# Three of the probability sums move from VectorE to GpSimd

**Profiler page.** How to read it: one execution, slowest core, us unless ns; L and a number is a source line. 1 busy time by engine, 2 the same in 40 slices (tenths; PEclk the granted TensorE clock), 3 DMA queues, 4 the chain that set the end, 5 groups by cost and what they waited for, 6 DMA issues and landing times.

```text
span 145.5 us, 2581 instructions; the slowest of 8 cores (144.2 to 145.5 us)
## 1 busy us (share of the span) xinstructions
PE 134.2 (92%) x830; PEld 113.7 (78%) x830; DVE 110.2 (76%) x281; ACT 73.0 (50%) x169; POOL 80.6 (55%) x87
## 2 busy tenths in 40 slices
PE   6978689999999999999999999999999999989920
PEld 2567459887889888888888999888888899969910
DVE  6286767998977857899969832969999721999783
ACT  3048734576652566452544516455635349827610
POOL 7403995859349828999854633467774661000260
PEclk9999999999999999999999999999999999999996
DMA  4989998930000000000000000000000000000001
GB/s 147 199 105 201 384 341 220 274 163 17 5 0 0 2 2 0 5 0 0 0 5 0 0 0 0 7 0 0 0 0 0 0 5 2 0 0 7 0 0 36
DMA packets 3625, 7.73 MB, mean 53 GB/s; under 512 B 790, under 2 KB 1308, under 8 KB 3612
## 3 DMA queue, kind: packets, MB, share of 16 engines
q1 hardware_dynamic: 3612, 7.57, 18.9%
HBM read 7.44 MB, written 0.13 MB: 52 GB/s over the span
## 4 chain that ended last, share of the span: by engine, by line
PE 75%; DVE 11%; DMA 7%; issue 2%; SPq 1%; ACT 1%; POOL 1%; DVEq 0%; ACTq 0%; POOLq 0%
DMA consts<-in_consts 7%; PE ps L955 6%; PE ps L967 6%; PE ps L957 5%; PE ps L956 5%; PE ps L958 5%; PE ps L980 5%; PE ps L983 5%; PE ps L981 5%; PE ps L930 5%; PE ps L1054 5%; PE ps L931 5%; PE ps L1016 3%; PE ps L1010 3%; PE ps L989 2%
## 5 line engine op out<-in xcount | busy, mean ns | idle before, releaser
L352 POOL TENSOR_TENSOR probs_lo<-probs,probs_hi 128x512 fp32r<-128x512 f32 (+3 forms) x40 | 47.8, 1195 | 34.3 <-ACT probs_hi L528 29.0
L524 ACT ACTIVATE probs<-ps 128x512 f32<-128x512 f32 (+3 forms) x40 | 21.4, 534 | 48.0 <-PE ps L967 48.0
L657 DVE TENSOR_TENSOR prob_sums<-prob_sums,probs 128x512 f32<-128x512 f32 (+3 forms) x33 | 30.6, 928 | 5.6 <-ACT probs L524 4.7
L528 ACT ACTIVATE probs_hi<-ps 128x512 fp32r<-128x512 f32 (+3 forms) x40 | 21.2, 530 | 0.0
L609 DVE TENSOR_REDUCE part_max<-ps 128x1 f32<-128x512 f32 x24 | 15.4, 685 | 6.0 <-PE ps L931 5.8
L980 PE MATMUL ps<-probs_hi,xr_hi 128*128 128x512 f32 (+3 forms) x40 | 16.1, 403 | 0.0
L930 PE MATMUL ps<-xt_hi,a_hi 128*128 128x512 f32 (+3 forms) x40 | 14.8, 376 | 1.0 <-DVE part_max L609 0.4
L955 PE MATMUL ps<-a_hi,xt_hi 128*128 128x512 f32 (+3 forms) x40 | 15.7, 393 | 0.0
L967 PE MATMUL ps<-q_hi_max,pos_lo 68*128 68x512 f32 (+6 forms) x40 | 15.3, 382 | 0.0
L957 PE MATMUL ps<-a_hi,xt_lo 128*128 128x512 f32 (+3 forms) x40 | 14.6, 366 | 0.0
L983 PE MATMUL ps<-probs_lo,xr_hi 128*128 128x512 f32 (+3 forms) x40 | 14.6, 366 | 0.0
(11 more groups left out here) (196 smaller groups left out, 287.9 us busy)
## 6 DMA issues: line engine op xcount, KB each, us to landing
keys<-in_keys SPq DMA_DIRECT2D x4, 512.0 KB, 10.2
w_ffn<-in_ew SPq DMA_DIRECT2D x2, 768.0 KB, 13.9
x_rows<-in_x_rows SPq DMA_DIRECT2D x4, 256.0 KB, 11.5
query_side<-in_query_side SPq DMA_DIRECT2D x1, 512.0 KB, 3.8
w_ffn<-in_aw SPq DMA_DIRECT2D x2, 256.0 KB, 9.2
wq_rest<-in_wq_rest SPq DMA_DIRECT2D x1, 256.0 KB, 4.1
wk<-in_wk SPq DMA_DIRECT2D x1, 256.0 KB, 5.2
gens<-in_gens SPq DMA_DIRECT2D x1, 256.0 KB, 12.5
```

What stands on the lines that cost most here:

```text
L352: pool.tensor_tensor(dst, src, high, ALU.subtract).then_inc(S[signal], 1)
L657: dve.tensor_tensor(sums, sums, new, ALU.add).then_inc(S["sums_added"], 1)
```

**Starting point.**

| | before |
|---|---|
| time, median of 3 runs | 147.33 us (147.33 to 149.17) |
| the profiled execution's own time | 147.23 us |
| its span (slowest core) | 145.5 us (all cores 144.2 to 145.5) |
| busy PE / PEld | 134.2 us (92%) / 113.7 us (78%) |
| busy DVE / ACT / POOL | 110.2 (76%) / 73.0 (50%) / 80.6 us (55%) |
| chain that ended last, by engine | PE 75%, DVE 11%, DMA 7% |
| sums on DVE (line 657) | 33 instructions, 30.6 us |
| subtractions on POOL (line 352) | 40 instructions, 47.8 us |

**Reference program.**

```python
# attention: 2048 tokens, 8 heads of 64, causal
scores = einsum('bhtd,bhsd->bhts', q, k) / sqrt(64)
scores = where(causal, scores, -inf)
probs = softmax(scores, axis=-1)      # exp of scores, divided by its sum over the keys
attn = einsum('bhts,bhsd->bhtd', probs, v)
x = layernorm(x + attn @ Wo)
# then a feed-forward block: a dense part, six experts with the best two chosen,
# four rotations by expm(gens[i]), a gate, and a second layernorm
```

**Modification.** After its subtraction of piece 6, 7 or 9, GpSimd waits until all earlier pieces are in the sums, adds `probs` of that piece to `prob_sums`, and signals. VectorE leaves these three additions out; its next one waits, as before, for the count of sums. Pieces 6 and 7 are 512 columns wide, piece 9 is 384. Data, types and values are the same.

```diff
+GPSIMD_ADDS = (6, 7, 9)
...
                 lower(probs_lo[:, n % PROB_BUFS, cols_of], probs[:, n % PROB_BUFS, cols_of], probs_hi[:, n % HIGH_BUFS, cols_of], "probs_low_ready")
+                if n in GPSIMD_ADDS:
+                    c = PIECES[n][0]
+                    pool.wait_ge(S["sums_added"], n)
+                    sums = by_head(prob_sums[:, c // PER_HALF, :, c % PER_HALF, :], n)
+                    pool.tensor_tensor(sums, sums, by_tile(probs[:, n % PROB_BUFS, :], n), ALU.add).then_inc(S["sums_added"], 1)
...
-                if n:
+                if n and n - 1 not in GPSIMD_ADDS:
                     add_sums(n - 1)
```

**Forecast.** TensorE was taken to set the pace from 36 to 50 us. Only piece 9 counted, 0.33 to perhaps 0.5 us, pieces 6 and 7 and GpSimd nothing: 147.33 - 0.4, or 146.9 us, range 146.4 to 147.7 us.

**Outcome.** The edit hardly moved the run time (-0.28%).

With the change the kernel takes 146.93 us (median of 21 runs, 146.51 to 147.64) against 147.48 us before (21 runs beside it). The ratio is 0.9972, with a 95% interval of 0.9960 to 0.9984: a gain of 0.41 us, clear of the noise, and under 2%. The ratio is that of the mean times (147.01 and 147.42 us), without the two runs before that took 149.17 and 149.38 us in a slower state of the chip, so it is nearer to 1 than that of the two medians.

A forecast was written before the change was run, and what follows sets the result against it.

The forecast's parts named there:

- the wait behind piece 9: VectorE's 1.00 us addition at 48.19 us delays the take-out TensorE's four transposes wait for; removal gains 0.33, perhaps 0.5 us.
- a short gap before them: TensorE's gap ahead of the four transposes, claimed to raise the 0.33 us gain to perhaps 0.5 us.
- Pieces 6 and 7 are worth nothing: Moving these VectorE additions gains nothing, since VectorE already idles 0.48 and 1.23 us for TensorE's scores after them.
- The price on GpSimd: Each addition on GpSimd was estimated at 1.3 to 1.6 us, from its subtraction of the same width at 1.29 us.
- the subtraction behind that of piece 9: GpSimd's next subtraction, pushed back by about 1 us because only 0.41 us is idle; claimed to cost nothing.
- an idle stretch of 2.33 us: GpSimd idle time of over 2 us, in which the addition of piece 6 was claimed to fit.
- The rival: GpSimd's strided addition takes over 3 us and slows VectorE, TensorE waits about 1 us: 148.3 us; no separate chance given.

**Why the prediction was right, and where it missed.**

The prediction was 146.9 us, and the kernel took 146.93 us (ratio to the kernel before 0.9972, a gain of 0.41 us). It was right for the reason it gave, the wait behind piece 9; it was wrong that moving piece 7 changes nothing.

**The main cause.** The gain is TensorE's wait for one result on VectorE. Before, VectorE made the addition of piece 9 (1.00 us) ahead of the take-out of a matrix exponential's product, and TensorE's next four transposes waited for that take-out. With only piece 9 moved to GpSimd the kernel gained nearly all (146.90 us, ratio 0.9976), and with all additions left on VectorE but that of piece 9 put behind the take-out it gained too (146.97 us, ratio 0.9983; the kernel before took 147.25 us beside both). The stretch of TensorE from its four transposes beside piece 6 to its first score matmul of piece 12 took 12.37 us before, 11.96 us in both of these, and 11.89 us with the change (medians of the eight cores). So the order on VectorE was the cost, and moving work to GpSimd was one way to change it.

**What of the addition counted.** The prediction took 0.33 us from the transposes (0.77 against 0.44 us) and a short gap before them, at most 0.5 us in all, though the addition takes 1.00 us. That held: with only piece 9 moved the transposes fell from 0.77 to 0.46 us, which is 0.31 us, and they start 0.12 us earlier in the stretch, together some 0.4 us. The take-out itself starts 1.1 us earlier with the change, and TensorE, busy with other work until then, can't use the rest. Behind this stretch all others kept their length within 0.03 us, so the gain reached the end, as predicted.

**Pieces 6 and 7 are worth nothing.** The prediction said so because VectorE already idled 0.48 and 1.23 us behind these two additions, waiting for TensorE's scores. True of piece 6 (alone: 147.27 us, as before, ratio 1.0002). Of piece 7 it missed, in two small ways. The piece was judged by VectorE's idle time alone, and not by what both engines do to each other next. Before, VectorE's additions of pieces 8 and 10 and GpSimd's subtractions of piece 8 and of the position table (`pos_lo`) were:

```profile
45.87 0.90 DVE L657 TENSOR_TENSOR prob_sums<-prob_sums,probs 128x512 f32<-128x512 f32 x1
...
49.89 0.72 DVE L657 TENSOR_TENSOR prob_sums<-prob_sums,probs 128x256 f32<-128x256 f32 x1
```

```profile
42.30 1.44 POOL L352 TENSOR_TENSOR probs_lo<-probs,probs_hi 128x512 fp32r<-128x512 f32 x1 [2.07 <-ACT probs_hi L528]
...
44.95 1.26 POOL L352 TENSOR_TENSOR pos_lo<-keys,pos_hi 64x512 fp32r<-64x512 f32 x1
```

With piece 7 on GpSimd, VectorE no longer holds up GpSimd's subtraction of piece 8 (1.29 us, where it took 1.44 us before), so GpSimd's next instructions end 0.14 us earlier, and VectorE's addition of piece 8 ends 0.07 us sooner (0.82 against 0.90 us). This addition lay on the chain that ended last too, as all of VectorE's work from 44.48 us to the take-out did; the prediction named only piece 9 there. So the change had 0.07 us more in the stretch than piece 9 alone (11.89 against 11.96 us). But it also cut the lead with which VectorE issues this addition before GpSimd finishes `pos_lo`, from 0.34 to 0.19 us. On one core of the kernel with only pieces 6 and 7 moved, GpSimd went first all the same, and the core lost 1.24 us. That kernel was slower than before (147.48 against 147.25 us, ratio 1.0022, interval 1.0005 to 1.0039). That the shorter lead is what lets GpSimd go first was argued from these numbers, not shown: the held-up core had a lead of 0.18 us, the 31 others of the kernels with piece 7 moved 0.18 to 0.20 us. What the experiments show is that the wide spread came with piece 7: the slowest core took 145.9 us or more in 9 of the 32 runs compared of kernels that move it, and in none of the 82 beside them of kernels that don't. The kernel with the change had such a core in 2 of its 21 runs, but 19 of the 21 runs of the kernel before beside it lay as far apart as 147.14 and 147.78 us, so how much piece 7 cost there is not shown.

**The price on GpSimd.** The prediction had 1.3 to 1.6 us for each addition, and the subtraction behind that of piece 9 pushed back by about 1 us. Measured were 1.31 and 1.29 us for 512 columns and 0.99 us for piece 9. The estimate took the width of pieces 6 and 7 for piece 9, which has 384 columns. So that subtraction came later not by 1 us but by 0.45 us (9.87 us into the stretch against 9.42 us before). The addition of piece 6, which was to fit in an idle stretch of 2.33 us, had less of it, since it first waits 0.63 us for VectorE's sum of the pieces before; 0.44 us were left. None of this lay on the path: with only one column of each piece added on GpSimd the stretch stayed at 11.89 us.

**The rival.** The prediction's way to a slower kernel had additions of over 3 us on GpSimd that slow VectorE beside them, for 148.3 us. The additions took at most 1.31 us. The two engines do hold each other up, but mostly off the path: VectorE's addition of piece 10 took 2.37 us with the change, and VectorE still idled 1.02 us behind it. The Trainium skill's page "SBUF — State Buffer", section "Who interferes with whom", says that a VectorE instruction with two SBUF inputs contends with a GpSimd instruction that reads SBUF. The traces agree, and show that it had a part in the cost before as well: the addition of piece 9 was issued at 48.19 us, GpSimd's subtraction of piece 10 ran from 48.04 to 48.78 us, and the addition ended at 49.19 us, 0.41 us behind it. It took 1.00 us for 384 columns, where the addition of piece 7 took 0.69 us for 512.

**What to carry to other kernels.**

Price an instruction by what waits behind it on its own queue, not by its length: here 1.00 us of addition was worth 0.41 us to TensorE, and two others of together 1.87 us were worth next to nothing. And count every instruction on that queue ahead of the one that someone waits for: a delay of the addition of piece 8 reached TensorE as well. Before moving work to another engine, try putting it behind the instruction that someone waits for; that alone brought most of this gain. And where two engines block each other, moving work off the path can still shift when they meet, so look at the spread of the slowest core as well as at the median.

**What the runs showed of the hardware.**

How VectorE and GpSimd take turns was not as expected. VectorE's addition of piece 10 (256 columns), issued at 49.11 us while GpSimd was at the subtraction that ended at 49.53 us, let two more GpSimd instructions pass that began at 49.50 and 50.74 us, and ended at 51.48 us. This was no chance: it took 2.37 to 2.39 us on all eight cores, and the same with piece 9 alone moved. In the kernel before, in the same place, it took 0.72 us. Yet at the end of GpSimd's subtraction `pos_lo` VectorE's addition of piece 8, issued only 0.18 to 0.20 us earlier, went first on 31 of the 32 cores of the four traced kernels with piece 7 moved; with a lead of 0.32 to 0.35 us it did on all 32 cores of the four others. The same section of the Trainium skill's page "SBUF — State Buffer" says that issue order, and not the shape of an instruction, decides who blocks. The 31 cores fit that; the held-up core and the addition of piece 10 do not. What decides a handover was not tried, and stays open.
